# GpSimd adds three of VectorE's six products of a scan step into the first term, and the diagonals of the initial states come from the host

## The chip, the cores and the metric

One Trainium2 chip, all eight cores. Every core runs the same program on its own 2048 tokens (512 of each of 4 sequences); no data passes between cores. The time is that of the slowest core in device microseconds. Engines: TensorE (PE), VectorE (DVE), ScalarE (ACT), GpSimd (POOL); SyncE (SP) issues most DMAs.

## The reference, cut to what matters

The layer is: x + attn_a(norm(x)), + ffn, + attn_b, + ffn. The change touches attn_a alone:

```
xt    = relu(concat(x, tanh(relu(x@Wl1)@Wl2)) @ Wf1) @ Wf2      # x: normalised, 1024 wide
Bm    = xt @ W2 + b2;  Cm = xt @ W3 + b3                        # 16 wide
delta = softplus(xt @ W1 + b1)
dA    = exp(-celu(delta[..., None] * A))                        # 1024 x 16 per token
h     = dA * state_init + xt[..., None] * (delta[..., None] * Bm[..., None, :])
out   = sum over n of Cm[n] * h[:, n]
```

So out = xt * delta * sum_n(Bm[n] * Cm[n]) + sum_n(state[d, n] * Cm[n] * dA[d, n]). The first summand is "the first term"; the second is the scan's sum over 16 values of n. No step depends on an earlier token: "scan" is a name only. celu(z) is max(z,0) + exp(min(z,0)) - 1, hence two exponents, one inside the other.

## The kernel before, in words

**First stage (a1, 0 to 192 us).** In four groups j of 512 tokens TensorE computes lifted, xt (XTB, bf16), the B rows (A_BM) and the C rows (C16); wl1(j+1), bcsum(j-1), then wl2 and wf2 in turn, w2, wf1, transposes, w3: that is TensorE's written order. GpSimd multiplies the B and C rows (L337, `A_BC`), and TensorE's bcsum (L413) sums them over n by a matmul with ones into SB. GpSimd also loads weights and, at its start, issues five of 30 weight casts (DRAM f32 to DRAM bf16, 2 MB written each, L308), and builds the diagonals: for each of 8 chunks dc of 128 channels ten 128x128 matrices, the identity times the state of value n (L327, 80 instructions), in two buffers; SP stores each chunk to `dgd` in DRAM (L281), and GpSimd waits for the store of chunk dc-2 before it writes chunk dc (L325). Two chunks stand ahead of each L337. SP's order: x, constants, bias-row inputs; diagonal stores 0 and 1; the bias rows' stores `bqb`, `b23b` (six, L287 and L289); diagonal stores 2 to 7. `a1_stored` (L339) makes SP, ScalarE, VectorE and GpSimd (not TensorE) wait for the stores of the C rows, the bias rows and the diagonals before the scan.

**The scan (a2, 192 to 942 us).** 16 blocks k: half h of the tokens (1024) by chunk dc (128 channels), a tile is 128x1024 f32. A block has 16 steps q = 16k + n. For each step:
- ScalarE: exp1(q) (L663) writes a ring buffer `RING[q % 7]` = exp(min(A,0)*delta), waiting for the sum that freed the buffer 7 steps ago; later g(q) (L677) takes the outer exponent in place. Its order is exp1(q+2), g(q).
- VectorE: mid(q) (L717) between the two exponents; its order is mid(q+2), then for n in DVE_N = (4, 6, 8, 10, 12, 14) the product (L748) with the state and with the C row, which TensorE has spread over 128 partitions into PSUM (spread, L603).
- GpSimd: for the ten n of POOL_N the product with a C row that came broadcast by DMA (CBT, L784), strictly in the order of n; the state is missing from it.
- TensorE: sums the 16 tiles in PSUM, two f32 matmuls each, four records of L609 (add): for POOL_N with the diagonal (DIAG) as stationary, which multiplies by the state, for DVE_N with the identity. Its order for a VectorE n: wait for the product, spread of the next VectorE n, sum.

At n = 0 of block k+1 TensorE waits for copy-out k, sums 0, then turns (L596) block k's result; at n = 1 z(k+1) (16 matmuls, L578). VectorE at n = 0: copy-out k (L727: OT = PSUM + T1), which waits for sum 15 of block k, and the first term k+1 (L707, T1); GpSimd multiplies T1 by SB at n = 1 (L771) and adds the next delta at n = 9 (L766). On n = 0 and 8 GpSimd issues a weight cast (L308), in most blocks. SP loads DIAG for each block (L800, two buffers) and, behind the first load, ten broadcasts of C (L297).

State factors: celu's -1 is handled by a factor e: the states are multiplied by e = exp(1) (C_STE), by VectorE in the first stage.

Of the kernel before, what the change touches and what calls it, by code (L numbers as in the profile page):

```python
# [24 lines left out]
RING_A = 7  # L25
POOL_N = (0, 1, 2, 3, 5, 7, 9, 11, 13, 15)
DVE_N = (4, 6, 8, 10, 12, 14)
CASTS_FIRST = 5


# [9 lines left out]
C_BL1, C_BL2, C_BF1, C_BF2, C_AB1, C_A, C_ST = 706, 707, 715, 716, 724, 732, 860  # L40
C_B23 = 988
C_IN = 990
C_AM, C_NAP, C_STE = 990, 1118, 1246

AWK = {"wf2": 0, "w1": 1024}
AWF = {"wl1": 0, "wl2": 1024, "wf1": 2048, "w2": 4096, "w3": 4224}
# [24 lines left out]
def build_once(values):  # L71
# [15 lines left out]
    din("fB23", (128, 128))  # L87
    dtmp("w1b", (1024, 8192), BF16); dtmp("w2b", (1024, 8192), BF16); dtmp("w3b", (1024, 8192), BF16)
    dtmp("swb", (768, 8192), BF16); dtmp("wab", (128, 32768), BF16)
    dtmp("dgd", (1024, 1280), F32)  # L90
    dtmp("cmat", (16, 2048), BF16); dtmp("b23b", (24, 2048), BF16); dtmp("bqb", (3, 4096), BF16)
    dtmp("xsd", (SLOTS * TILE, D), BF16); dtmp("yd", (SLOTS * TILE, D), F32)
    out_tok = nc.dram_tensor("out_tok", [TPC, D], F32, kind="ExternalOutput")
# [1 line left out]
    with ExitStack() as ctx:  # L95
# [93 lines left out]
        st_c = [Sig(ctx, nc, f"c{h}_stored", values, 16) for h in range(2)]  # L189
        ld_cb = [Sig(ctx, nc, f"c_broadcast{i}", values, 16) for i in range(10)]  # L190
        ld_dg = [Sig(ctx, nc, f"diagonals{i}_loaded", values, 16) for i in range(2)]
        st_dg = [Sig(ctx, nc, f"diagonals{i}_stored", values, 16) for i in range(2)]
        pre = [Sig(ctx, nc, f"weights_cast{i}", values, 16) for i in range(3)]
        ld_fw = [Sig(ctx, nc, f"expert_weights{i}_loaded", values, 16) for i in range(4)]
        ld_sw = [Sig(ctx, nc, f"shared_weights{i}_loaded", values, 16) for i in range(4)]
# [70 lines left out]
        def a1_sync(e):  # L266
            for j in range(4):
                src = bass.AP(dr["x_tok"], j * 128 * 1024, [[1024, 128], [512 * 1024, 4], [1, 1024]])
                ld_x[j].inc(e.dma_start(out=X[:, j * 4096:(j + 1) * 4096].rearrange("p (a b) -> p a b", b=1024),
                                        in_=src), "x")  # L270
                if j == 0:
                    ld_c.inc(e.dma_start(out=CBF[:, :], in_=dr["c_b16"][:, :]))
                    ld_c.inc(e.dma_start(out=CF[:, 0:C_IN], in_=dr["c_f32"][:, :]), "all")
            ld_sel.inc(e.dma_start(out=SEL[:, :], in_=dr["c_sel"][:, :]), "all")
            ld_bi.inc(e.dma_start(out=BI[0:32, 0:128], in_=dr["bB"][:, :]))
            ld_bi.inc(e.dma_start(out=BI[0:32, 128:256], in_=dr["bBg"][:, :]))
            ld_bi.inc(e.dma_start(out=BI[:, 256:384], in_=dr["fB23"][:, :]), "all")

            def store_diagonals(dc):
                e.wait_ge(po.sem, po.of("diag", dc))  # L280
                st_dg[dc % 2].inc(e.dma_start(out=dr["dgd"][dc * 128:(dc + 1) * 128, :], in_=DIAG[dc % 2][:, :]), dc)  # L281

            store_diagonals(0)
            store_diagonals(1)
            e.wait_ge(ve.sem, ve.of("bias_rows", 3))
            for h in range(3):
                st_bi.inc(e.dma_start(out=bass.AP(dr["bqb"], h * 4096, [[128, 32], [1, 128]]), in_=BIS[h][0:32, :]))  # L287
            for h in range(3):
                st_bi.inc(e.dma_start(out=bass.AP(dr["b23b"], h * 8 * 2048, [[128, 128], [1, 128]]),  # L289
                                      in_=BIS[3 + h][:, :]), "all" if h == 2 else h)  # L290
            for dc in range(2, NCK):
                store_diagonals(dc)

        def broadcast_c(e, h, i):

            src = bass.AP(dr["cmat"], POOL_N[i] * 2048 + h * 1024, [[0, 128], [1, 1024]])
# [14 lines left out]
        def a1_gpsimd(e):  # L311
            ld_af.inc(e.dma_start(out=AFW[:, :].rearrange("p (a b) -> p a b", b=1088),
                                  in_=dr["aWf"][:, :].rearrange("p (a b) -> p a b", b=1088)), "all")
            ld_a2.inc(e.dma_start(out=AK[:, 0:1024], in_=dr["aWk"][:, 0:1024]), "all")

            e.wait_ge(ld_x[3].sem, ld_x[3].of("x"))
            ld_a1.inc(e.dma_start(out=AK[:, 1024:9216].rearrange("p (a b) -> p a b", b=1024),
                                  in_=dr["aWk"][:, 1024:9216].rearrange("p (a b) -> p a b", b=1024)), "all")
            for b in range(CASTS_FIRST):
                cast_block(e, b)  # L320

            def diagonals(dc):

                if dc > 1:
                    e.wait_ge(st_dg[dc % 2].sem, st_dg[dc % 2].of(dc - 2))  # L325
                for i, n in enumerate(POOL_N):
                    po.inc(e.tensor_scalar_mul(DIAG[dc % 2][:, i * 128:(i + 1) * 128], ID32, cf(C_STE + dc * 16 + n)),  # L327
                           "diag", dc)

            e.wait_ge(ve.sem, ve.of("factors"))  # L330
            for j in range(4):
                diagonals(2 * j)
                diagonals(2 * j + 1)
                e.wait_ge(ac.sem, ac.of("cm", j))
                if j > 0:
                    e.wait_ge(te.sem, te.of("bcsum", j - 1))
                po.inc(e.tensor_tensor(A_BC[:, :], A_BM[:, :], C16[:, j * 512:(j + 1) * 512], ALU.mult), "bc", j)  # L337

        def a1_stored(e):  # L339

            e.wait_ge(st_c[0].sem, st_c[0].of(0))
            e.wait_ge(st_c[1].sem, st_c[1].of(1))
            e.wait_ge(st_bi.sem, st_bi.of("all"))
            for b in range(2):
                e.wait_ge(st_dg[b].sem, st_dg[b].of(6 + b))


        def a1_tensor(e):
            def transposes(j):
# [162 lines left out]
        def a1_vector(e):  # L512
# [36 lines left out]
            e.wait_ge(ld_c.sem, ld_c.of("all"))  # L549
            ve.inc(e.tensor_scalar_min(cf(C_AM, 128), cf(C_A, 128), 0.0))  # L550
            ve.inc(e.tensor_scalar(cf(C_NAP, 128), cf(C_A, 128), 0.0, -1.0, ALU.max, ALU.mult))
            ve.inc(e.tensor_scalar_mul(cf(C_STE, 128), cf(C_ST, 128), float(np.exp(1.0))), "factors")
            norm(1)
            norm(2)
            for j in range(4):
# [14 lines left out]
        def a2_tensor(e):  # L570
# [46 lines left out]
            for k in range(16):  # L617
                if k > 0:
                    e.wait_ge(ve.sem, ve.of("oc", k - 1))
                for n in range(N16):  # L620
                    q = 16 * k + n
                    if n in POOL_N:
                        i = POOL_N.index(n)
                        if i == 0:
                            e.wait_ge(ld_dg[k % 2].sem, ld_dg[k % 2].of(k))
                        e.wait_ge(po.sem, po.of("p", q))
                        add(RING[q % RING_A], DIAG[k % 2][:, i * 128:(i + 1) * 128], n == 0, n == N16 - 1, "acc", q)
                    else:
                        i = DVE_N.index(n)
                        e.wait_ge(ve.sem, ve.of("p", q))  # L630
                        if i < 5:
                            spread(16 * k + DVE_N[i + 1])
                        elif k < 15:
                            xt(k + 1)
                        add(RING[q % RING_A], ID32, n == 0, n == N16 - 1, "acc", q)
                    if n == 0 and k > 0:
                        turn(k - 1)
                    if n == 1 and k < 15:
                        z(k + 1)
                    if n == 2:  # L640

                        if k > 0:
                            e.wait_ge(ve.sem, ve.of("xadd", k - 1))
                        else:
                            e.wait_ge(ve.sem, ve.of("t1", 0))
                        spread(16 * k + DVE_N[0])
            turn(15)

        def a2_scalar(e):
# [6 lines left out]
            def exp1(q):  # L656
                k, n = q // 16, q % 16
                if n == 0:
                    e.wait_ge(po.sem, po.of("del", k))
                if q >= RING_A:  # L660
                    e.wait_ge(te.sem, te.of("acc", q - RING_A))
                c = C_AM + (k % NCK) * 16 + n
                ac.inc(e.activation(RING[q % RING_A][:, :], DEL[k % 2][:, :], AF.Exp, scale=cf(c)), "e1", q)  # L663

# [8 lines left out]
            for q in range(256):  # L673
                if q + 2 < 256:
                    exp1(q + 2)
                e.wait_ge(ve.sem, ve.of("mid", q))
                ac.inc(e.activation(RING[q % RING_A][:, :], RING[q % RING_A][:, :], AF.Exp), "g", q)  # L677
                if q % 16 == 8 and q < 240:
                    delta(q // 16 + 1)

        def a2_vector(e):
# [38 lines left out]
            def copy_out(k):  # L720
# [2 lines left out]
                    e.wait_ge(te.sem, te.of("turn", k - 1))  # L723
                if k < 15:
                    e.wait_ge(po.sem, po.of("del", k + 1))
                e.wait_ge(po.sem, po.of("t1", k))
                ve.inc(e.tensor_tensor(OT[:, :], PS[0][:, :], T1[:, :], ALU.add), "oc", k)  # L727

            def residual(k):
# [10 lines left out]
            for q in range(256):  # L740
# [3 lines left out]
                if n in DVE_N:  # L744
                    e.wait_ge(te.sem, te.of("cb", q))
                    e.wait_ge(ac.sem, ac.of("g", q))
                    r = RING[q % RING_A]
                    ve.inc(e.scalar_tensor_tensor(r[:, :], r[:, :], cf(C_STE + (k % NCK) * 16 + n), PS[2][:, :],  # L748
                                                  ALU.mult, ALU.mult), "p", q)
                if n == 0 and k > 0:  # L750
                    copy_out(k - 1)
# [10 lines left out]
        def a2_gpsimd(e):  # L762
# [13 lines left out]
            for q in range(256):  # L776
                k, n = q // 16, q % 16
                r = RING[q % RING_A]
                if n in POOL_N:
# [2 lines left out]
                        e.wait_ge(ld_cb[i].sem, ld_cb[i].of(k // NCK))  # L782
                    e.wait_ge(ac.sem, ac.of("g", q))
                    po.inc(e.tensor_tensor(r[:, :], r[:, :], CBT[:, i * 1024:(i + 1) * 1024], ALU.mult), "p", q)  # L784
                if n == 9 and k < 15:
                    delta(k + 1)
                if n == 1 and k > 0:
# [827 lines left out]
def _prep_inputs(inputs):  # L1615
# [46 lines left out]
    b[:, 256:384] = 1.0  # L1662
    g["c_b16"] = b.astype(ml_dtypes.bfloat16)
    g["c_sel"] = np.repeat(np.eye(16, dtype=np.float32), 128, axis=1).astype(ml_dtypes.bfloat16)
    g["bBg"] = np.concatenate([gamma.reshape(24, 128), lin_gamma.reshape(8, 128)])
    return {k: np.ascontiguousarray(v) for k, v in g.items()}

# [16 lines left out]
```

## Time and profile before

| what | value |
| --- | --- |
| three runs, us | 3551.27, 3554.22, 3867.93; median 3554.22 |
| profiled execution, us | 3550.67 |
| its span, slowest core (5) | 3549.1 |
| spans of the eight cores | 3503.9 to 3549.1 |
| busy, us: PE, DVE, ACT, POOL | 3032.2, 1348.9, 1148.6, 987.5 |
| first stage, scan | 0 to 192, 192 to 942 |

The span is from the first to the last instruction of the slowest core; the execution's own time is 1.6 us longer. All rows are of core 5. Busy time of an engine is the time in which it executes; what it waits for stands in square brackets behind an instruction, as [us <- releaser]. PEclk is the granted TensorE clock as a share of 2.4 GHz: it has two levels, 1.2 and 2.4 GHz, and a mean between them is a mix.

### The profile page before, as it was taken

Reading aid. Unit: us, or ns where it says so; the run is one execution under the profiler, and the core shown is the slowest. Engines: PE = TensorE matmul, PEld = TensorE weight load, DVE = VectorE, ACT = ScalarE, POOL = GpSimd, SP = SyncE. Lnnn points to the kernel's source line nnn. Section 1 sums busy time; section 2 is a strip of 40 time slices with the busy share of each in tenths; the row PEclk is TensorE's granted clock in tenths of the full one; section 3 lists DMA queues with packets and bytes.
Section 4 is the critical chain, followed back from the end, with each engine's and each line's share of the span. In section 5 each row is a group of like instructions: output and inputs, shape, how many; then the busy total and the mean of one; then the engine's idle time right before and its main releaser. Section 6 shows DMA issues by size and latency. Waiting matters only on the chain.

```text
span 3549.1 us, 40617 instructions; the slowest of 8 cores (3503.9 to 3549.1 us)
## 1 busy us (share of the span) xinstructions
PE 3032.2 (85%) x14224; PEld 1470.8 (41%) x14224; DVE 1348.9 (38%) x1833; ACT 1148.6 (32%) x1519; POOL 987.5 (28%) x707
## 2 busy tenths in 40 slices
PE   4366899999777799999998977873889999999899
PEld 2122333333463345555543423321833555555444
DVE  6145777787632221111112226566432111111122
ACT  3255778787521122222221122220321222222211
POOL 2344665665316421111107400000021111111173
PEclk9677999999858899999999989887589999999999
DMA  9879994540345479999965120000111799999663
GB/s 186 122 107 149 136 154 78 110 104 15 87 132 174 143 262 317 312 319 310 320 231 193 60 95 0 1 1 28 45 72 48 258 311 315 315 316 313 248 193 108
DMA packets 113859, 593.47 MB, mean 167 GB/s; under 512 B 10459, under 2 KB 34331, under 8 KB 92155
## 3 DMA queue, kind: packets, MB, share of 16 engines
q0 software_dynamic: 37040, 406.15, 41.6%
q1 hardware_dynamic: 52990, 172.61, 15.3%
q10 hardware_dynamic: 23632, 12.12, 1.6%
q8 instruction: 119, 1.95, 0.2%
q14 instruction: 78, 0.64, 0.1%
HBM read 557.95 MB, written 162.19 MB: 203 GB/s over the span
## 4 chain that ended last, share of the span: by engine, by line
PE 76%; DVE 8%; DMA 6%; issue 3%; another core or an unknown queue 3%; POOL 2%; ACT 1%; SPq 0%; DVEq 0%; ACTq 0%; POOLq 0%
PE psum L998 12%; PE psum L609 11%; PE psum L1180 9%; PE psum L1164 9%; PE psum L1152 9%; PE psum L1014 6%; PE psum L1387 5%; PE psum L847 2%; PE psum L1166 2%; PE psum L1182 2%; PE psum L578 2%; PE psum L1411 1%; PE psum L856 1%; PE psum L1129 1%
## 5 line engine op out<-in xcount | busy, mean ns | idle before, releaser
L998 PE MATMUL psum<-XNT,FWR 128*128 128x512 bf16 x2048 | 475.3, 396 | 98.6 <-DVE PRB L1057 71.6
L784 POOL TENSOR_TENSOR RING<-RING,CBT 128x1024 f32<-128x1024 f32 x160 | 340.3, 2139 | 265.4 <-ACT RING L677 250.7
L609 PE MATMUL psum<-RING,DIAG 128*128 128x512 f32 x640 | 328.8, 639 | 82.7 <-DMA DIAG<-dgd 30.1
L1197 ACT ACTIVATE HB<-psum,RT 128x256 bf16<-128x256 f32 x368 | 174.6, 474 | 610.0 <-PE psum L1152 609.8
L998 PEld LDWEIGHTS psum<-XNT,FWR 128*128 128x128 bf16 x2048 | 206.4, 101 | 364.3 <-issue 142.4
L1164 PE MATMUL psum<-FWR,XST 128*128 128x512 bf16 x1472 | 349.2, 380 | 0.0
L1180 PE MATMUL psum<-FWR,HB 128*128 128x512 bf16 x1472 | 349.2, 380 | 0.0
L1076 POOL DMA_INDIRECT FWR<-w1b,RTI x46 | 43.2, 940 | 1070.4 <-DVE RT L944 579.8
L1152 PE MATMUL psum<-XST,FWR 128*128 128x256 bf16 x2944 | 333.3, 274 | 3.3 <-DVE XST L1211 3.1
L1211 DVE COPY XST<-psum 128x1024 bf16<-128x1024 bf16 x92 | 59.3, 686 | 708.2 <-PE psum L1129 708.2
L717 DVE SCALAR_TENSOR_TENSOR RING<-psum,CF,RING 128x1024 f32<-128x1024 f32 x256 | 320.2, 1278 | 11.1 <-ACT RING L663 10.9
L677 ACT ACTIVATE RING<-RING 128x1024 f32<-128x1024 f32 x256 | 267.3, 1045 | 132.9 <-DVE RING L717 132.9
L663 ACT ACTIVATE RING<-DEL,CF 128x1024 f32<-128x1024 f32 x256 | 290.3, 1135 | 42.1 <-PE psum L609 39.5
L1152 PEld LDWEIGHTS psum<-XST,FWR 128*128 128x128 bf16 x2944 | 266.3, 98 | 67.9 <-issue 14.1
L1033 ACT ACTIVATE SIL<-psum 128x512 f32<-128x512 f32 x128 | 76.4, 597 | 642.2 <-PE psum L998 642.2
L1014 PE MATMUL psum<-FWR,PRB 128*128 128x512 bf16 x1024 | 223.6, 379 | 17.5 <-DVE PRB L1057 17.5
L1228 DVE TENSOR_TENSOR YS<-psum,X3S 128x512 f32<-128x512 f32 x184 | 127.3, 692 | 269.4 <-PE psum L1182 269.4
L609 PEld LDWEIGHTS psum<-RING,DIAG 128*128 128x128 f32 x640 | 127.1, 206 | 245.1 <-issue 243.0
L1057 DVE TENSOR_TENSOR PRB<-SIL,psum 128x512 bf16<-128x512 f32 x128 | 87.2, 687 | 367.0 <-PE psum L998 339.9
L609 PE MATMUL psum<-RING,CF 128*128 128x512 f32 x384 | 202.9, 654 | 0.0
L1203 ACT COPY X3S<-psum 128x512 f32<-128x512 f32 x184 | 107.8, 586 | 287.8 <-PE psum L1166 287.8
L1164 PEld LDWEIGHTS psum<-FWR,XST 128*128 128x128 bf16 x1472 | 132.8, 98 | 162.6 <-issue 31.3
(182 smaller groups left out, 3341.2 us busy)
## 6 DMA issues: line engine op xcount, KB each, us to landing
yd<-YS SPq DMA_DIRECT2D x92, 512.0 KB, 6.7
FWR<-swb SPq DMA_DIRECT2D x12, 2048.0 KB, 16.3
XSL<-xsd SPq DMA_DIRECT2D x46, 512.0 KB, 15.1
w1b<-fW POOLq DMA_DIRECT2D x8, 2048.0 KB, 25.3
w3b<-fW POOLq DMA_DIRECT2D x8, 2048.0 KB, 23.9
w2b<-fW POOLq DMA_DIRECT2D x8, 2048.0 KB, 23.4
WFB<-bW SPq DMA_DIRECT2D x32, 512.0 KB, 5.3
swb<-fSw POOLq DMA_DIRECT2D x6, 2048.0 KB, 42.7
```

The source lines that it names most:

```text
L609: m = e.matmul(PS[0][:, j * 512:(j + 1) * 512], stationary, what[:, j * 512:(j + 1) * 512], start=first, stop=last)
L663: ac.inc(e.activation(RING[q % RING_A][:, :], DEL[k % 2][:, :], AF.Exp, scale=cf(c)), "e1", q)
L677: ac.inc(e.activation(RING[q % RING_A][:, :], RING[q % RING_A][:, :], AF.Exp), "g", q)
L717: ve.inc(e.scalar_tensor_tensor(r[:, :], zp(k)[:, :], cf(c), r[:, :], ALU.mult, ALU.subtract), "mid", q)
L784: po.inc(e.tensor_tensor(r[:, :], r[:, :], CBT[:, i * 1024:(i + 1) * 1024], ALU.mult), "p", q)
L998: mm = e.matmul(bank(2 * m + ic % 2), w[m][:, kc * 1024 + ic * 128:kc * 1024 + (ic + 1) * 128], XNT[:, kc * 2048 + tc * 512:kc * 2048 + (t ...
L1014: mm = e.matmul(bank(4 + d % 2), PRB[:, ic * 512 + (d // 2) * 128:ic * 512 + (d // 2 + 1) * 128], w[2][:, ic * 1024 + (d % 2) * 512:ic * 1 ...
L1152: m = e.matmul(bank(2 + hc % 2)[:, 0:TILE], w[:, kc * 1024 + hc * 128:kc * 1024 + (hc + 1) * 128], xst[:, kc * TILE:(kc + 1) * TILE], star ...
L1164: e.matmul(bank(4 + nh), xst[:, kc * TILE + s * 128:kc * TILE + (s + 1) * 128], w[:, kc * 1024 + nh * 512:kc * 1024 + (nh + 1) * 512], sta ...
L1180: e.matmul(bank(6 + nh), hb[:, kc * TILE + s * 128:kc * TILE + (s + 1) * 128], w[:, kc * 1024 + nh * 512:kc * 1024 + (nh + 1) * 512], star ...
L1197: ac.inc(e.activation(HB[t % 2][:, hc * TILE:(hc + 1) * TILE], bank(2 + hc % 2)[:, 0:TILE], AF.Silu, bias=RT[:, B1S + t * 8 + hc:B1S + t * ...
L1387: e.matmul(bank(1 + v % 3), B_XT[:, kc * 512 + s * 128:kc * 512 + (s + 1) * 128], BWQ[:, kc * 3072 + c * 512:kc * 3072 + (c + 1) * 512], s ...
```

## The change

In the scan the products of n = 6, 10 and 14 are no longer summed by TensorE. GpSimd adds each, in f32, into T1 at its place in GpSimd's order of n (behind the wait for VectorE's product), and the ring buffer is free when that is done. Copy-out waits for the last addition in place of L771. The other three VectorE products and the ten of GpSimd are summed as before. The diagonals are an input, made on the host: L327 and L281 with their waits and semaphores go, and L337 has nothing ahead of it but its own inputs. The factor e moves from the states into the outer exponent, as a bias of 1.0.

```diff
+SUM_N = (6, 10, 14)
-    dtmp("dgd", (1024, 1280), F32)
+    din("dgd", (1024, 1280))
 (a1_sync)
-            def store_diagonals(dc):
-                e.wait_ge(po.sem, po.of("diag", dc))
-                st_dg[dc % 2].inc(e.dma_start(out=dr["dgd"][dc * 128:(dc + 1) * 128, :], in_=DIAG[dc % 2][:, :]), dc)
-            store_diagonals(0)
-            store_diagonals(1)
...
-            for dc in range(2, NCK):
-                store_diagonals(dc)
 (a1_gpsimd)
-            def diagonals(dc):
-                if dc > 1:
-                    e.wait_ge(st_dg[dc % 2].sem, st_dg[dc % 2].of(dc - 2))
-                for i, n in enumerate(POOL_N):
-                    po.inc(e.tensor_scalar_mul(DIAG[dc % 2][:, i * 128:(i + 1) * 128], ID32, cf(C_STE + dc * 16 + n)),
-                           "diag", dc)
-            e.wait_ge(ve.sem, ve.of("factors"))
             for j in range(4):
-                diagonals(2 * j)
-                diagonals(2 * j + 1)
 (a1_stored)
-            for b in range(2):
-                e.wait_ge(st_dg[b].sem, st_dg[b].of(6 + b))
 (a1_vector)
-            ve.inc(e.tensor_scalar_mul(cf(C_STE, 128), cf(C_ST, 128), float(np.exp(1.0))), "factors")
 (a2_tensor)
-                        add(RING[q % RING_A], ID32, n == 0, n == N16 - 1, "acc", q)
+                        if n not in SUM_N:
+                            add(RING[q % RING_A], ID32, n == 0, n == N16 - 1, "acc", q)
 (a2_scalar)
-                    e.wait_ge(te.sem, te.of("acc", q - RING_A))
+                    if (q - RING_A) % 16 in SUM_N:
+                        e.wait_ge(po.sem, po.of("psum", q - RING_A))
+                    else:
+                        e.wait_ge(te.sem, te.of("acc", q - RING_A))
...
-                ac.inc(e.activation(RING[q % RING_A][:, :], RING[q % RING_A][:, :], AF.Exp), "g", q)
+                ac.inc(e.activation(RING[q % RING_A][:, :], RING[q % RING_A][:, :], AF.Exp, bias=1.0), "g", q)
 (a2_vector: copy_out; the product takes C_ST for C_STE)
-                e.wait_ge(po.sem, po.of("t1", k))
+                e.wait_ge(po.sem, po.of("psum", 16 * k + SUM_N[-1]))
 (a2_gpsimd)
+                elif n in SUM_N:
+                    e.wait_ge(ve.sem, ve.of("p", q))
+                    po.inc(e.tensor_tensor(T1[:, :], T1[:, :], r[:, :], ALU.add), "psum", q)
```

## Rows read from the trace of the kernel before

**Rows 1.** windows of core 5 by stretch; the column line says what stands where
```profile
core 5: us, PE busy (x) PEld busy (x) DVE busy (x) ACT busy (x) POOL busy (x), PEclk, DMA share, GB/s
0.00:192.00 192.00, 83.36 (x360) 32.54 (x360) 73.69 (x173) 50.89 (x69) 57.15 (x96) 0.78 0.84 149
337.97:901.25 563.28, 514.91 (x1326) 207.13 (x1326) 440.63 (x364) 447.20 (x443) 344.91 (x174) 0.94 0.59 98
720.00:760.00 40.00, 36.46 (x101) 14.49 (x101) 33.00 (x29) 33.64 (x34) 26.46 (x14) 1.00 0.61 122
940.00:1280.00 340.00, 257.73 (x1201) 156.70 (x1202) 115.10 (x247) 69.47 (x82) 128.19 (x88) 0.77 0.56 167
```

**Rows 2.** chain that ended last, first stage (start us, us, what)
```profile
53.79 38.47 DMA dgd<-DIAG
...
135.27 27.39 another core or an unknown queue
```

**Rows 3.** TensorE's timeline, first stage (start us, us, instruction, idle before it)
```profile
103.55 1.89 PE L365 MATMUL psum<-A_XT,AFW 128*128 128x512 bf16 x8
135.41 2.04 PE L413 MATMUL psum<-A_BC,ONE 16*128 16x512 f32 x2 [29.97 <-POOL A_BC L337]
...
150.70 0.60 PE L395 MATMUL psum<-H,AK 128*128 128x512 bf16 x2
175.67 2.04 PE L413 MATMUL psum<-A_BC,ONE 16*128 16x512 f32 x2 [24.36 <-POOL A_BC L337]
...
192.63 6.14 PE L578 MATMUL psum<-XTB,AK 128*128 128x512 bf16 x16 [1.17 <-ACT SB L489]
```

**Rows 4.** DMA issues, first stage (KB each, us from issue to landing); the last row is of 168 to 175 us
```profile
w3b<-fW POOLq DMA_DIRECT2D x1, 2048.0 KB, 113.6
...
b23b<-BIS SPq DMA_DIRECT2D x3, 32.0 KB, 72.4
...
dgd<-DIAG SPq DMA_DIRECT2D x2, 640.0 KB, 2.9
```

**Rows 5.** timelines of GpSimd and TensorE at the start of the scan
```profile
262.61 4.20 POOL L784 TENSOR_TENSOR RING<-RING,CBT 128x1024 f32<-128x1024 f32 x2 [14.55 <-DMA CBT<-cmat]
...
294.75 3.75 PE L609 MATMUL psum<-RING,DIAG 128*128 128x512 f32 x4 [26.13 <-DMA DIAG<-dgd]
```

**Rows 6.** chain that ended last, one block of the scan
```profile
556.58 1.24 DVE OT L727
...
574.79 1.20 DVE RING L748
...
582.03 0.53 PE psum L603 x2
582.56 3.63 PE psum L609 x8
...
598.70 1.24 DVE OT L727
```

**Rows 7.** VectorE's timeline, two copy-outs of the scan
```profile
728.69 1.22 DVE L727 TENSOR_TENSOR OT<-psum,T 128x1024 f32<-128x1024 f32 x1 [2.48 <-PE psum L609]
...
769.37 1.22 DVE L727 TENSOR_TENSOR OT<-psum,T 128x1024 f32<-128x1024 f32 x1 [2.48 <-PE psum L609]
```

**Rows 8.** groups of instructions by line, 13 blocks of the scan (337.97 to 901.25 us)
```profile
L784 POOL TENSOR_TENSOR RING<-RING,CBT 128x1024 f32<-128x1024 f32 x131 | 278.7, 2140 | 188.2 <-ACT RING L677 188.1
...
L677 ACT ACTIVATE RING<-RING 128x1024 f32<-128x1024 f32 x208 | 217.3, 1045 | 100.4 <-DVE RING L717 100.4
...
L766 POOL TENSOR_TENSOR DEL<-DEL,OT 128x1024 f32<-128x1024 f32 x13 | 30.9, 2374 | 0.0
```

**Rows 9.** GpSimd's timeline, the block of rows 6
```profile
572.36 2.14 POOL L784 TENSOR_TENSOR RING<-RING,CBT 128x1024 f32<-128x1024 f32 x1 [4.36 <-ACT RING L677]
...
582.35 2.37 POOL L766 TENSOR_TENSOR DEL<-DEL,OT 128x1024 f32<-128x1024 f32 x1
...
592.17 4.24 POOL L784 TENSOR_TENSOR RING<-RING,CBT 128x1024 f32<-128x1024 f32 x2 [1.83 <-ACT RING L677]
```

More of the change, by code:

```diff
@@ L42 @@
 C_IN = 990
-C_AM, C_NAP, C_STE = 990, 1118, 1246
+C_AM, C_NAP = 990, 1118
 AWK = {"wf2": 0, "w1": 1024}
@@ L191, in build_once @@
         ld_dg = [Sig(ctx, nc, f"diagonals{i}_loaded", values, 16) for i in range(2)]
-        st_dg = [Sig(ctx, nc, f"diagonals{i}_stored", values, 16) for i in range(2)]
         pre = [Sig(ctx, nc, f"weights_cast{i}", values, 16) for i in range(3)]
@@ L747, in a2_vector @@
                     r = RING[q % RING_A]
-                    ve.inc(e.scalar_tensor_tensor(r[:, :], r[:, :], cf(C_STE + (k % NCK) * 16 + n), PS[2][:, :],
+                    ve.inc(e.scalar_tensor_tensor(r[:, :], r[:, :], cf(C_ST + (k % NCK) * 16 + n), PS[2][:, :],
                                                   ALU.mult, ALU.mult), "p", q)
@@ L1664, in _prep_inputs @@
     g["c_sel"] = np.repeat(np.eye(16, dtype=np.float32), 128, axis=1).astype(ml_dtypes.bfloat16)
+    dg = np.zeros((8, 128, len(POOL_N), 128), np.float32)
+    dg[:, p, :, p] = f("attn_a_state_init")[0].reshape(8, 128, 16)[:, :, list(POOL_N)].transpose(1, 0, 2)
+    g["dgd"] = dg.reshape(1024, 128 * len(POOL_N))
     g["bBg"] = np.concatenate([gamma.reshape(24, 128), lin_gamma.reshape(8, 128)])
```

## The prediction

> **What bounds the kernel now.** I read the split by stretch first, because the change touches two stages of five only. The first stage (projections, 0 to 192 us) keeps TensorE busy 83 of 192 us, so something else sets its length. In the scan (13 blocks of 16 steps, 337.97 to 901.25 us) TensorE is busy 515 of 563 us, ScalarE 447, VectorE 441, GpSimd 345 [rows 1]. From here on a block is counted from one copy-out (L727) to the next.
>
> Then the chain of waits in order of time. In the first stage it runs through GpSimd's diagonals: L327 may not write a diagonal buffer again before its store has landed, and three stores hold it: the first for 38.47 us, the last, which stands as an unknown queue, for 27.39 us, and one like it between them [rows 2]. GpSimd's product L337 for the row sums is queued behind those diagonals, TensorE's bcsum (L413) waits for it, and everything TensorE has left is queued behind bcsum: idle 29.97 us, then 24.36 us [rows 3].
>
> In the scan the chain of one block (556.58 to 598.70) is TensorE's nearly throughout: copy-out, then sum 0, transposes, sum 1, z, sum 2 and the spread for product 4 up to about 568.5; a short piece of VectorE and ScalarE up to product 6, which ends at 575.99; from there sums and spreads back to back (two sums 3.63 us, one spread 0.53) until the next copy-out [rows 6]. The block took 42.12 us, the mean of 13 is 563.28/13 = 43.33. One stretch of 40 us ran at a granted clock of 1.00, where the mean is 0.94 [rows 1]; the block in it took some 40.7 us (its copy-outs start at 728.69 and 769.37 [rows 7]). So about 2.6 us of a block is TensorE at its lower level, 1.2 GHz, and 40.7 is the block without it.
>
> The three other engines have 33.9 to 34.4 us of work a block (441/13 and 447/13) and GpSimd 26.5 (345/13), but they work in queues that wait for each other: GpSimd idles for ScalarE's second exponent, ScalarE for VectorE's middle step, L717 [rows 8].
>
> **The change, first stage.** 80 diagonals of GpSimd and eight stores on SP's queue go; the loads of the diagonals in the scan stay as they are. The exponent's bias of 1 in place of a factor e in the states costs nothing: L654 already runs with a bias of 1 at the price of its kind. One 128x128 product of VectorE goes from the first stage too, a fraction of a us ahead of a wait for the next x.
>
> TensorE is through with wl1 at 105.44. ScalarE evicts the C rows while wl1 runs, and L337 takes a good microsecond behind them, so bcsum(1) can start at about 106.0, not 135.41: 29.4 us. From bcsum(1) to where TensorE stalled again, at 150.70 + 0.60, are 15.9 us, and another 2 for L337: bcsum(2) follows at about 124, 22 us more. From there to z(0) it was 192.63 - 175.67 = 17.0 us, which gives z(0) at 141: 51.6 us by TensorE's own chain [rows 3].
>
> But SP, ScalarE, VectorE and GpSimd leave the stage only when the bias rows' stores have landed. The last three were issued at 88 to 90 us and the middle one took 72.4 us: it landed at about 161, with the last of the five early weight casts (issued 47.3, 113.6 us: 161.0) [rows 4]. They did not matter because the diagonals were later still. Ahead of them on SP's queue stood two diagonal stores; these go. Bounds: if the small stores now pass the casts at the pace of an unloaded one, the chain's 141 to 147 decides and the gain is 51 at most; if they end only with the casts, these themselves end earlier by what the first four stores took of the DMA engines (2.9 us for one once the casts had ended [rows 4], some 3 to 8 us in all by my estimate), at 153 to 158. I take 155.5, because a store that lands just when the casts do is one that waited for them. Stage start 192.5 to 155.5: **37 us off**, ends 30 and 51.
>
> The Trainium skill (DMA: Bandwidth & Descriptors, "Queues, rings and completion order") says that each DMA engine takes turns between queues a packet at a time, a packet being several descriptors. By that the small rows would be through in a few turns and the stage would start at 141 to 147; no row shows them without a diagonal store ahead.
>
> **The start of the scan.** Block 0 waits for a broadcast of C (POOL L784, 14.55 us) and block 1's first sum for its diagonals (PE, 26.13 us) [rows 5]. Both are loads issued at the stage's start and slowed by casts that GpSimd issues in the same block, so they move with the stage: I count them unchanged, 0. They also cover what the change does to block 0. If instead they land at the old absolute time, the 37 us are lost (rival below).
>
> **The change, a block of the scan.** TensorE loses three sums of 1.8 us (3.63/2): 5.4 us [rows 6]. GpSimd gets three additions. The trace has no such addition on it, but L766 adds two f32 tiles of this size: 2374 ns [rows 8]. 3 x 2.37 = 7.1 us, so GpSimd has 33.6 us a block. Totals would allow 36 us a block. The queue order does not, and this is the step that decides. GpSimd's queue now has the addition of product 6 between products 5 and 7, of 10 between the next block's delta and product 11, of 14 between products 13 and 15, and each addition waits for VectorE's product, so the multiplication behind it waits as well. I walk the block of [rows 6], with GpSimd's places in it from [rows 9], at full clock:
>
> - Product 6 ends at 575.99 as before (nothing ahead of it changes). Addition 6 ends at 578.45. Multiplication 7, which ran at 572.36, is queued behind it: 578.45 to 580.60.
> - TensorE's sum 7 waits for it, then the spread for 10: 583.1. Before, this spread began at 581.96 and now it begins at about 582.5.
> - Product 10 ends at about 584.5; GpSimd has multiplication 9 and the delta until 585.1, then addition 10 until 587.5, then multiplication 11 (was at 584.7, right behind the delta) until 589.6.
> - Sum 11 until 591.5, spread 14 until 592.1, product 14 until 593.6. Addition 14 until 596.0, multiplication 15 (was 592.17) until 598.2.
> - Sum 15 until 600.1, copy-out at 600.4 instead of 598.70: **a block of 43.8 us** at full clock.
>
> So relative to this block 1.7 us more, although it held one sum at the lower clock, and 3.1 more than the 40.7 of a block without any. After the copy-out the order of before returns: multiplication 1 ends ahead of the first term, as now. A cast's issue on GpSimd (0.53 us, most blocks) now lies on the path: 0.5 more.
>
> Now the clock. TensorE had short waits in this block (idle about 1.8 us before product 6 and 1.9 after the copy-out), and a sum behind them took 3.6 us, not 1.8. In the new block it waits 4 us before sum 7, 2.5 before sum 11, 2 before sum 15 and again behind the copy-out, and each of these is on the path. Each hit costs up to 1.8 us. None: 44.3. All four: about 50. The stretch 940 to 1280, TensorE busy 76%, had 0.77 [rows 1], and the new block would be busy about 75% (37 us less 5.4, some 3.5 for the clock, of 47). I take 47.0, some two hits of a possible four, that is 3.7 over 43.33.
>
> The sum in the profiled execution (span 3549.1, its own time 3550.67): first stage -37; block 0: 0; blocks 1 to 14: 14 x 3.7 = +52; block 15, which has no further block to prepare: +3. Behind the scan nothing changes: shared and routed experts start from a stage barrier. 3550.67 - 37 + 55 = 3569. The median of the three runs, 3554.22, is 3.5 above that execution: **3572 us**, no change by a measurement that tells about 2% (71 us).
>
> **The rivals.**
> - A: GpSimd keeps up and TensorE's 5.4 us come off. For it: GpSimd idle 188 us in 13 blocks for ScalarE alone [rows 8]. Against it: multiplication 7 cannot pass addition 6. Block of 40 us: -37 - 15 x 3.3 = 3467 (with the 3.5). Chance 0.09.
> - B: no more clock loss than the walk at full speed, block 44.3: -37 + 15 = 3532. Chance 0.16.
> - C, the slower side: the lower clock takes the whole path. From 50.5 us a block on (z, 3.45 us, and the transposes at half speed too), 15 x 7.2 = 108 - 37: 3625; from 7.2 us a block over 43.33 it is over 2%. Chance 0.15.
>
> That it is less busy TensorE which is given the lower clock is the rule of the Trainium skill (TensorE: Matmul & The Clock Gate, "What's actually happening"). It speaks against this change: work taken from TensorE is paid back in clock; by it alone C would be nearer than B, and the granted clocks of rows 1 agree in direction (1.00, 0.94 and 0.77, busy 91, 91 and 76%), not in size.
> - D: the first stage's gain is given back at the start of the scan, because the diagonals of block 1 land when the DMA engines have worked off the same bytes. For it: the casts fill the DMA engines from 45 us on [rows 4]. Against it: these casts have ended before the stage starts. 3572 + 37 = 3609. Chance 0.10.
> - E: the change moves neither: a store of another queue holds the stage as long as the diagonals did. The 55 us alone, 3609 again; it shares D's chance.
>
> **How the numbers follow.** The forecast (stage 30 to 51 off, block 45.3 to 49) has 0.50 and reaches from 3533 to 3609. A at 3467 is left out, B is in, the near half of C and all of D are in: 3510 to 3632. Faster by over 2% (below 3483): A, 0.08. Slower (above 3625): the far half of C and the tail of D, 0.14. Within: 0.78.
>
> **What would show it.** Right: z(0) near 141 to 145 with VectorE's first relu at 150 to 160; additions at 2.37 us; multiplication 7 straight behind addition 6, and TensorE's waits ended by GpSimd (L784), not by VectorE; copy-outs 45 to 49 us apart; granted clock of the scan 0.80 to 0.88; everything behind the scan moved as one piece. Wrong: ScalarE or VectorE without idle time and blocks near 37 to 40 (A); the first diagonals landing near 294 (D); the stage starting at 141 to 147, which would be 10 us better.

## The result and the profile after

3599 us against 3548 us: the ratio is 1.0153, interval 1.0113 to 1.0192 (both kernels also have executions in which one die runs slower, which is why the plain median after is 3621.11; all comparisons here leave them out). The forecast was 3572 in 3510 to 3632 and a change within 2%: the direction is right and the time within the range; of the 51 us that it got slower 18 were foreseen. It is the sum of a first stage that got shorter and of blocks that got longer.

Where the first stage ends, core 0 of the kernel after. TensorE's z(0), then VectorE's first relu with what it waited for, then the DMA issues of the stage:

```profile
115.86 1.18 PE L391 MATMUL psum<-A_BC,ONE 16*128 16x512 f32 x2 [1.73 <-POOL A_BC L318]
...
131.95 6.21 PE L555 MATMUL psum<-XTB,AK 128*128 128x512 bf16 x16 [1.17 <-ACT SB L467]
```

```profile
155.25 1.28 DVE L672 TENSOR_SCALAR DEL<-psum,CF 128x1024 f32<-128x1024 f32 x1 [32.97 <-DMA b23b<-BIS]
```

```profile
w3b<-fW POOLq DMA_DIRECT2D x1, 2048.0 KB, 107.1
...
b23b<-BIS SPq DMA_DIRECT2D x3, 32.0 KB, 70.4
```

bcsum(2) no longer waits 24.36 us [rows 3] but 1.73. z(0) starts at 131.95 (133.72 on core 5), where it was 192.63 and 141 was forecast. VectorE still stands until 155.25, and its wait is ended by the store of the bias rows, issued at 83 us and 70.4 us on its way; the last early cast lands in the same few us. On the eight cores this relu starts at 155.1 to 158.7; before, it waited for z(0) and started at 194.9 to 201.4.

The scan by windows of core 5, which was the core profiled before; the second window runs over 13 blocks from copy-out to copy-out as in [rows 1]:

```profile
core 5: us, PE busy (x) PEld busy (x) DVE busy (x) ACT busy (x) POOL busy (x), PEclk, DMA share, GB/s
0.00:155.00 155.00, 83.98 (x378) 33.59 (x378) 69.68 (x172) 50.08 (x69) 9.82 (x16) 0.91 0.95 150
290.15:928.41 638.26, 484.92 (x1170) 182.49 (x1170) 440.68 (x365) 453.81 (x442) 434.59 (x213) 0.86 0.58 88
```

638.26/13 = 49.1 us a block for 43.33 before; TensorE busy 76% where it was 91%, granted clock 0.86 for 0.94. GpSimd's 434.6/13 = 33.4 us are the 33.6 of the forecast.

One block of core 0, copy-out at 433.32 and the next at 482.41. First GpSimd, then TensorE (start us, us, instruction, idle before it); in this file L769 is the addition, L766 the multiplication, L586 a sum, L580 a spread:

```profile
452.86 2.37 POOL L769 TENSOR_TENSOR T<-T,RING 128x1024 f32<-128x1024 f32 x1 [8.10 <-DVE RING L730]
455.17 2.14 POOL L766 TENSOR_TENSOR RING<-RING,CBT 128x1024 f32<-128x1024 f32 x1
457.25 0.53 POOL L300 DMA_DIRECT2D w3b<-fW  x1
457.79 2.14 POOL L766 TENSOR_TENSOR RING<-RING,CBT 128x1024 f32<-128x1024 f32 x1
459.89 2.35 POOL L748 TENSOR_TENSOR DEL<-DEL,OT 128x1024 f32<-128x1024 f32 x1
463.50 2.38 POOL L769 TENSOR_TENSOR T<-T,RING 128x1024 f32<-128x1024 f32 x1 [1.26 <-ACT RING L659]
465.83 4.23 POOL L766 TENSOR_TENSOR RING<-RING,CBT 128x1024 f32<-128x1024 f32 x2
473.85 2.38 POOL L769 TENSOR_TENSOR T<-T,RING 128x1024 f32<-128x1024 f32 x1 [3.79 <-DVE RING L730]
476.17 4.21 POOL L766 TENSOR_TENSOR RING<-RING,CBT 128x1024 f32<-128x1024 f32 x2
```

```profile
452.86 0.59 PE L580 MATMUL psum<-C,SEL 16*128 16x512 bf16 x2 [1.63 <-DVE RING L730]
457.46 3.75 PE L586 MATMUL psum<-RING,DIAG 128*128 128x512 f32 x4 [4.01 <-POOL RING L766]
...
468.11 3.56 PE L586 MATMUL psum<-RING,DIAG 128*128 128x512 f32 x4 [2.05 <-POOL RING L766]
...
478.45 3.65 PE L586 MATMUL psum<-RING,DIAG 128*128 128x512 f32 x4 [2.14 <-POOL RING L766]
```

The sum behind the copy-out at 433.32 is the fourth that stands behind a wait:

```profile
434.90 1.96 PE L586 MATMUL psum<-RING,DIAG 128*128 128x512 f32 x4 [1.90 <-DVE OT L709]
```

Compare [rows 9]: multiplication 7 started 15.8 us after the copy-out (572.36 - 556.58), now 21.9 (455.17 - 433.32), straight behind addition 6, which waited 8.10 us for product 6. TensorE stands 4.01, 2.05 and 2.14 us, each time released by GpSimd, and each sum behind such a wait takes 3.56 to 3.75 us, where one at the full clock takes 1.9. Behind the copy-out the sum took 1.96 us: not every wait costs it.

### The profile page after: what moved, and what is told of

The parts are those of the page before. It is cut to its first block, busy times and chain, and to the rows that moved or that the text cites. A ratio compares the mean times of both kernels' runs of the same rounds, so it can differ in the third digit from the quotient of the medians.

```text
span 3594.4 us, 40018 instructions; the slowest of 8 cores (3567.4 to 3594.4 us)
## 1 busy us (share of the span) xinstructions
PE 2976.5 (83%) x13833; PEld 1441.3 (40%) x14032; DVE 1347.0 (37%) x1832; ACT 1155.4 (32%) x1519; POOL 1054.1 (29%) x675
## 4 chain that ended last, share of the span: by engine, by line
PE 72%; DVE 9%; POOL 6%; issue 5%; DMA 4%; ACT 2%; another core or an unknown queue 1%; SPq 0%; DVEq 0%; POOLq 0%; ACTq 0%
PE psum L983 11%; PE psum L1137 9%; PE psum L1165 9%; PE psum L1149 9%; PE psum L586 7%; PE psum L999 6%; PE psum L1372 5%; POOL RING L766 3%; PE psum L832 3%; POOL T L769 2%; PE psum L1151 2%; PE psum L1167 2%; DVE RING L730 2%; PE psum L841 2%; PE psum L555 1%
## 5 line engine op out<-in xcount | busy, mean ns | idle before, releaser
L586 PE MATMUL psum<-RING,DIAG 128*128 128x512 f32 x640 | 381.0, 727 | 207.3 <-POOL RING L766 178.6
L766 POOL TENSOR_TENSOR RING<-RING,CBT 128x1024 f32<-128x1024 f32 x160 | 338.8, 2137 | 21.3 <-DMA CBT<-cmat 16.9
L1165 PE MATMUL psum<-FWR,HB 128*128 128x512 bf16 x1426 | 339.6, 380 | 2.4
L1149 PE MATMUL psum<-FWR,XST 128*128 128x512 bf16 x1426 | 339.3, 380 | 2.4
L586 PEld LDWEIGHTS psum<-RING,DIAG 128*128 128x128 f32 x640 | 134.3, 224 | 384.4 <-issue 382.2
L1165 PEld LDWEIGHTS psum<-FWR,HB 128*128 128x128 bf16 x1472 | 130.7, 98 | 162.0 <-issue 31.7
```

The costliest lines, as they stand in the source:

```text
L586: m = e.matmul(PS[0][:, j * 512:(j + 1) * 512], stationary, what[:, j * 512:(j + 1) * 512], start=first, stop=last)
L1149: e.matmul(bank(4 + nh), xst[:, kc * TILE + s * 128:kc * TILE + (s + 1) * 128], w[:, kc * 1024 + nh * 512:kc * 1024 + (nh + 1) * 512], sta ...
L1165: e.matmul(bank(6 + nh), hb[:, kc * TILE + s * 128:kc * TILE + (s + 1) * 128], w[:, kc * 1024 + nh * 512:kc * 1024 + (nh + 1) * 512], star ...
```

## The experiments

Every ratio is against the kernel before, run on the same chip.

**1. The first stage's part alone.** All 16 sums on TensorE again:

```diff
-                        if n not in SUM_N:
-                            add(...)
+                        add(RING[q % RING_A], ID32, n == 0, n == N16 - 1, "acc", q)
 (gpsimd) the branch "elif n in SUM_N" and the waits on "psum" taken out
```

> The first-stage part alone: diagonals from the host, bias of 1 in the outer exponent, and all 16 sums of a step on TensorE as before. Theory (the two parts are independent; the first stage ends when the bias rows' stores land with the early casts): stage start 153 to 159 us, first copy-out at 236 to 242, blocks of the scan as before (42.5 to 43.6 us), so 20 to 40 us faster than before, ratio 0.989 to 0.995. Rival (the gain is given back at the scan's start, where the loads wait for the casts): ratio 0.998 to 1.002, second copy-out at 320 or later on core 5.

Ratio 0.9899 (0.9875 to 0.9923), 3510.5 us. On core 5 the second copy-out is at 286.97 (before 337.97), 13 blocks take 560.40 us, 43.1 a block. As the theory had it: the shorter stage is kept, worth some 36 us (1.01% of 3546). One sign missed: the first copy-out came at 215.85 on core 5, not at 236 to 242, and block 1 then waited 29.30 us for its diagonals. So the loads still hold up the scan's start there, but they land earlier than before.

**2. The scan's part alone.** Diagonals built and stored as before, additions as in the change:

```diff
-    din("dgd", (1024, 1280))
+    dtmp("dgd", (1024, 1280), F32)
 (sync, gpsimd, stored) store_diagonals, diagonals and their waits put back, with C_ST
```

> The scan's part alone: GpSimd builds and stores the diagonals in the first stage as before (from the states without e, the bias of 1 is kept), and adds products 6, 10 and 14. Theory: first stage as before (start near 192), blocks of 48.8 us as with the whole change, 15 x 5.5 = 80 us slower than before, ratio 1.019 to 1.025. Rival (the changed timing of the early transfers causes part of the longer blocks): blocks under 47 us, ratio under 1.015.

Ratio 1.0267 (1.0242 to 1.0293), 3641 us, above the expected band. The blocks are as expected: 638.12/13 = 49.1 us on core 0. The surplus is 12 us over the 80 of the theory. On core 0, which ended last, some 10 of them lie at the scan's start (second copy-out at 348.26, on core 5 before at 337.97):

```profile
298.62 3.75 PE L608 MATMUL psum<-RING,DIAG 128*128 128x512 f32 x4 [34.20 <-DMA DIAG<-dgd]
```

34.20 us for the diagonals of block 1, 26.13 on core 5 before [rows 5]. So the early waits for DMA differ from core to core and from kernel to kernel by some 10 to 20 us, and the slowest core picks the worst. The longer blocks do not come from them: 13 blocks take 48.7 to 49.1 us each on all eight cores.

**3. The order of GpSimd's queue.** The same three additions, each one multiplication later:

```diff
                     po.inc(e.tensor_tensor(r[:, :], r[:, :], CBT[:, i * 1024:(i + 1) * 1024], ALU.mult), "p", q)
-                elif n in SUM_N:
-                    e.wait_ge(ve.sem, ve.of("p", q))
-                    po.inc(e.tensor_tensor(T1[:, :], T1[:, :], r[:, :], ALU.add), "psum", q)
+                if n - 1 in SUM_N:
+                    e.wait_ge(ve.sem, ve.of("p", q - 1))
+                    e.wait_ge(po.sem, po.of("t1", k) if n - 1 == SUM_N[0] else po.of("psum", q - 5))
+                    po.inc(e.tensor_tensor(T1[:, :], T1[:, :], RING[(q - 1) % RING_A][:, :], ALU.add), "psum", q - 1)
```

> The whole change, but in GpSimd's queue each addition stands behind the next multiplication (6 behind 7, 10 behind 11, 14 behind 15), same instructions and count. Theory (the order of GpSimd's queue makes sums 7, 11 and 15 late): TensorE's wait for L766-like multiplications nearly goes (before it 179 us in all), blocks 40.5 to 43 us, granted clock of the scan 0.90 or more, ratio 0.980 to 0.992 of before. Rival (GpSimd's added 7.1 us of work or TensorE's lost work and so its clock cost it, wherever the additions stand): blocks 46 to 49 us, ratio 1.005 to 1.016.

> The kernel with each addition one multiplication later, once more for an interval. Theory: blocks 40.7 us, 3475 to 3485 us, ratio 0.978 to 0.983. Rival (the single execution so far was a lucky one): ratio 0.987 or more.

The first gave 3477.8 us (one execution), the second 0.9811 (0.9791 to 0.9830), 3476.9. GpSimd in a block of core 0 (copy-outs at 406.02 and 446.77), then the windows of core 5 over 13 blocks:

```profile
422.40 2.14 POOL L766 TENSOR_TENSOR RING<-RING,CBT 128x1024 f32<-128x1024 f32 x1 [3.17 <-ACT RING L659]
426.22 2.38 POOL L770 TENSOR_TENSOR T<-T,RING 128x1024 f32<-128x1024 f32 x1 [1.68 <-DVE RING L730]
...
434.72 2.13 POOL L766 TENSOR_TENSOR RING<-RING,CBT 128x1024 f32<-128x1024 f32 x1
436.81 2.37 POOL L770 TENSOR_TENSOR T<-T,RING 128x1024 f32<-128x1024 f32 x1
...
442.21 2.15 POOL L766 TENSOR_TENSOR RING<-RING,CBT 128x1024 f32<-128x1024 f32 x1 [0.93 <-ACT RING L659]
444.31 2.36 POOL L770 TENSOR_TENSOR T<-T,RING 128x1024 f32<-128x1024 f32 x1
```

```profile
core 5: us, PE busy (x) PEld busy (x) DVE busy (x) ACT busy (x) POOL busy (x), PEclk, DMA share, GB/s
279.07:812.07 533.00, 458.94 (x1170) 171.60 (x1170) 439.68 (x365) 446.50 (x443) 434.67 (x214) 0.92 0.77 109
```

Multiplications 7, 11 and 15 (422.40, 434.72, 442.21) stand ahead of their additions. 533.00/13 = 41.0 us a block, 8.1 less than with the additions one place earlier, GpSimd busy as long (434.7 us for 434.6). TensorE's waits for multiplications fell from 106.9 to 47.0 us in the 13 blocks of core 5; they did not nearly go, as the theory had it, and what is left is mostly a wait of 1.9 to 2.5 us in front of each block's sum 0. The rival, that GpSimd's work or TensorE's missing work costs it wherever it stands, is out.

**4. The clock alone.** The change as it is, and TensorE adds zeros while it waits (it also waits once, ahead of z(0), until the tile of zeros is written):

```diff
                         if n not in SUM_N:
                             add(RING[q % RING_A], ID32, n == 0, n == N16 - 1, "acc", q)
+                        else:
+                            for z0 in range(28 if n == 6 else 16):
+                                e.matmul(PS[0][:, (z0 % 4) * 256:(z0 % 4 + 1) * 256], IDB, ZB[:, :],
+                                         start=False, stop=False)
```

> The whole change, and TensorE fills its waits for products 7, 11 and 15 with 28, 16 and 16 matmuls 128x256 bf16 that add zero to the sum. Theory (of the 5.5 us a block, 3.6 us are the queue order and the rest is the lower clock on sums 7, 11 and 15): granted clock of the scan 0.93 or more, each of the three sums 1.9 us instead of 3.6, blocks 44 to 45.5 us, ratio 0.994 to 1.003 of before. Rival (the clock is a bystander, the order is all): blocks 48 to 50 us, ratio 1.012 to 1.02.

Ratio 0.9977 (0.9958 to 0.9995), 3531.7 to 3539.6 us. The windows over a stretch of the scan on core 1, and TensorE in one of its blocks (L617 is the zeros):

```profile
core 1: us, PE busy (x) PEld busy (x) DVE busy (x) ACT busy (x) POOL busy (x), PEclk, DMA share, GB/s
300.00:860.00 560.00, 493.60 (x1884) 231.36 (x1883) 428.12 (x355) 434.27 (x429) 416.94 (x204) 0.99 0.71 92
```

```profile
443.09 3.23 PE L617 MATMUL psum<-ZB,CBF 128*128 128x256 bf16 x28
447.19 1.96 PE L586 MATMUL psum<-RING,DIAG 128*128 128x512 f32 x4 [0.86 <-POOL RING L771]
...
453.77 1.92 PE L617 MATMUL psum<-ZB,CBF 128*128 128x256 bf16 x16
456.58 1.95 PE L586 MATMUL psum<-RING,DIAG 128*128 128x512 f32 x4 [0.89 <-POOL RING L771]
...
462.97 1.91 PE L617 MATMUL psum<-ZB,CBF 128*128 128x256 bf16 x16
465.27 1.96 PE L586 MATMUL psum<-RING,DIAG 128*128 128x512 f32 x4 [0.40 <-POOL RING L771]
```

Granted clock 0.99, the three sums 1.95 to 1.96 us, the block 44.6 us (core 0: (867.64 - 285.09)/13 = 44.8; most are 44.5). The order is the same and TensorE still waits for GpSimd; only the clock is back. So of the 49.1 us, 4.3 to 4.6 were the lower clock, and 44.5 is a block of this queue order at the full clock; the walk's 43.8 plus the cast's 0.5 comes within 0.2 of it.

**5. TensorE's lost sums alone.** Products 6, 10 and 14 in no sum (the branch of L769 taken out, the ring buffer freed by the product; this part of the output is missing):

> Products 6, 10 and 14 of every step are made by VectorE but enter no sum: neither TensorE nor GpSimd adds them (this part of the scan's sum is left out). Theory (TensorE's lost sums cost nothing themselves; the additions in GpSimd's order do): TensorE waits for no multiplication behind an addition, blocks 39 to 42 us, 3450 to 3490 us. Rival (a less busy TensorE is given the lower clock and loses what it gained): granted clock of the scan under 0.88, blocks 44 us or longer.

3485.8 us (one execution); on core 5 546.31/13 = 42.0 a block, granted clock 0.92, where it was 0.94 before. Taking the sums from TensorE does not by itself bring the change's 0.86; experiment 4 shows that the waits in front of single sums do. It is about 1 us a block longer than experiment 3, which does more; most of its blocks are 40.15 or about 42 long, a few early ones 46 to 50, with sums at the lower clock in some. Why more of them fall there was not followed up.

**6. What ends the first stage.** On top of experiment 3, `CASTS_FIRST = 2` for 5:

> As the one before, and two early weight casts instead of five; the other three follow in the scan at GpSimd's next places. Theory (the stage ends when the bias rows' stores land, and they land with the early casts): these stores land near 110 us, the stage starts at 139 to 143 instead of 155, set by TensorE's own chain; the scan's first loads meet fewer casts; 10 to 20 us faster than with five, about 3463. Rival (the stores are slow by themselves, 70 us for small rows): stage start at 153 or later, time unchanged.

3457.8 and 3458.6 us, 18 to 19 us faster than experiment 3. The DMA issues, and VectorE's first relu on core 0 (L672; x16, first start 137.9):

```profile
b23b<-BIS SPq DMA_DIRECT2D x3, 32.0 KB, 15.5
```

```profile
L672 DVE TENSOR_SCALAR DEL<-psum,CF x16: 1273/1274/1284, 137.9 to 768.0; 128x1024 f32<-128x1024 f32 x16
```

The stores of the same small rows take 15.5 us for 70.4, and the stage ends with TensorE's chain: the relu starts at 137.4 to 139.9 on the eight cores. On core 5 the last of the two early casts lands near 99 (issued at about 46, 53.3 us on its way), and the rows, issued at 84, land there too, at 99 to 100 and not near 110 as expected: with two casts as with five they land with the last of them. Not all of the 18 to 19 us is the stage: on core 5, the slowest, the last copy-out came 7.9 us earlier than in the second execution of experiment 3 (845.27 for 853.12), as block 1 waits there for its loads, and the other 10 lie behind the scan.

**7. The clock again, on the better order.** On top of that, 12 zero matmuls before the wait for product 6 and 14 before the wait for multiplication 11:

> The kernel with each addition one multiplication later and two early casts, and TensorE fills two of its waits with matmuls 128x256 bf16 that add zero: 12 before the wait for product 6, 14 before the wait for multiplication 11. Theory (in a block of 40.7 us only sum 11 at the lower clock, 3.65 us for 1.95, is on the path): sums 7 and 11 take 1.9 to 2.0 us, granted clock of the scan 0.97 or more, blocks 38.8 to 39.8 us, 15 to 28 us faster than without, 3430 to 3445 us, ratio 0.968 to 0.973. Rival (ScalarE's and VectorE's queues set 40.7 already): blocks stay at 40.7, time 3458, ratio 0.975.

3454.7 and 3456.2 us, 2 to 4 us less than without, on another chip and too little for two executions each to tell. A miss of the theory; the rival's numbers came (blocks of 40.7, time 3458). The best kernel of the study, then, some 2.6% faster than the kernel before: 1.0% with the diagonals from the host (experiment 1), another 0.9% with the additions one place later, and most of the rest with two early casts. The windows of core 2, and from its chain of waits the end of one block, around its copy-out (L775 multiplies, L779 adds):

```profile
core 2: us, PE busy (x) PEld busy (x) DVE busy (x) ACT busy (x) POOL busy (x), PEclk, DMA share, GB/s
300.00:800.00 500.00, 435.63 (x1400) 181.27 (x1412) 413.63 (x344) 421.29 (x418) 410.84 (x204) 1.00 0.70 113
```

```profile
430.06 1.79 POOL T L779
...
432.37 2.16 POOL RING L775
...
434.66 1.96 PE psum L586 x4
```

The granted clock is 1.00 and sum 11 takes 1.96 us, as meant, yet the blocks stay at 40.75. The chain of a block passes through all four engines, and at its end through addition 14 and multiplication 0 of the next block, which sum 0 waits for by 2.45 us, as in experiment 3: a faster TensorE waits longer. Which engine's queue sets the 40.7 is not shown. Without any addition on GpSimd the shortest blocks are 40.1 (experiment 5) and 40.7 (before), so the rival's cause, the queues of ScalarE and VectorE, stays open too.

## Why the prediction was right, and where it was short

- **The first stage.** Right in mechanism and size: start 155.16 on core 0, 155.5 forecast, held by the bias rows' stores. TensorE's own chain, walked to z(0) at 141, was through at 132 to 134; it did not decide. Experiment 6 shows the cause: with fewer casts beside them these stores land early. The rule of the Trainium skill on taking turns between queues (DMA: Bandwidth & Descriptors, "Queues, rings and completion order") would have had the small rows through in a few turns and the start at 141 to 147 here; the measured 155.25 went the way of the rows.
- **The scan's start, "moved with the stage, 0".** Mis-sized. On core 5 the second copy-out came 47.8 us earlier (290.15 for 337.97), not 37 less 3.7: the relu started 40.2 us earlier, block 0 took 12.4 longer, of which 7.2 are a longer wait for the broadcasts of C (21.76 us for 14.55), and block 1 took 20.0 less, as it no longer waited for its diagonals. Mean over the eight cores: 28.8 us earlier, since four of them had waited less for these loads before (10.68 us for the diagonals on core 0, 26.13 on core 5). Core 5, the slowest, was the only one whose rows the term used.
- **GpSimd's queue order.** Right: multiplications 7, 11 and 15 straight behind additions 6, 10 and 14, and the walk's 43.8 plus 0.5 is close to experiment 4's 44.5. Experiment 3 shows it is the order and not the load.
- **The clock of a block.** The step that fell short: "some two hits of a possible four, I take 47.0". Three of the four sums behind a wait are hit in full in the block shown (3.75, 3.56 and 3.65 us) and the one behind the copy-out is not (1.96). The prediction reads the block before as if both of its sums behind a wait had taken 3.6 us; the one behind its copy-out took 1.95, from 558.17 on. The blocks are 46.7 to 51.3 long and 49.1 in the mean, at the upper end of the 45.3 to 49 given, so the term is 4.3 to 4.6 us and not 2.7. Over 13 blocks that is 27 us of 75: (49.1 - 47.0) x 13. Both bounds of the text held for the mean (44.3 and about 50).
- **Block 15:** +4.5 us on core 5 (40.76 for 36.28), +3 forecast. **Behind the scan**, forecast unchanged: from the last copy-out to the end 2611.6 us before and 2624.6 after on core 5; over the eight cores 2608 to 2617 before and 2607 to 2631 after. The other kernels lie in the same band (core 5: 2618 with host diagonals alone, 2612 in experiment 6). The mean over the eight cores is 2612.4 before and 2610.1 in experiment 2, 2618.8 after and 2618.1 in experiment 1, so it seems to go with the first stage's part and not with the additions; each is one execution. What moves it was not tried and stays open.
- Core 5 in all: -47.8 + 75.0 + 4.5 + 13.0 = 44.7 us of span, 3549.1 to 3593.8. The forecast for the same pieces was -33.3 + 48.1 + 3 + 0 = 18. That the total missed by no more than 27 us is in part luck: the 27 of the blocks and the 13 behind the scan were partly made up for by the 14.5 at the scan's start, and none of the three was foreseen.
- **The rivals.** A (blocks of 40 us) and D (the early gain given back) did not come; B's block without clock loss is experiment 4's, not the change's. C was nearer than its 0.15 says: the blocks' 49.1 lies between the forecast's 47.0 and C's 50.5. With the rule of the Trainium skill that a TensorE less busy is given the lower clock (TensorE: Matmul & The Clock Gate, "What's actually happening") the trace of the change agrees (busy 76% for 91%, clock 0.86 for 0.94). Experiment 5 takes the same work from TensorE and has the clock at 0.92 and shorter blocks than before: the work that is gone did not do it, the waits did.

## What to carry to other kernels

Before work is moved to an engine with idle time, look at where in its queue it goes: an in-order engine that waits in front of a new instruction holds back everything behind it, and here one place later in the queue was worth some 120 us (3599 to 3477). A wait of TensorE in front of a single matmul group can cost twice, the wait and the group at 1.2 GHz. Filling the wait with matmuls gives the clock back, but it pays only where nothing else holds the block (4.3 us a block in experiment 4, nothing in 7). Small stores on which a stage barrier waits are better issued where no long transfer is in flight: here they landed within a few us of the last early cast, with five casts and with two.

## What the runs showed of the hardware

- Matmuls that add zero, put into TensorE's waits, raised the granted clock of the scan: 0.86 to 0.99 (experiment 4) and 0.91 to 1.00 (7).
- Three rows' stores of 32 KB each took 70.4 us beside five f32-to-bf16 casts of 2 MB and 15.5 us beside two; in both they landed within a few us of the last cast.
- VectorE's product took 1.28 us in the kernel with GpSimd's additions and 1.27 in the one without (medians of 78): GpSimd's 7 us more a block did not slow it.
